# Summing squares over partitions: from a matmul with a folded identity to copies on GpSimd and a reduction on VectorE

## The chip, the cores and the metric

The kernel runs on one core of one Trainium2 chip. The metric is the device time of one execution in microseconds (us), the median of the runs made; lower is better.

## What is computed

For each of 128 samples `x[b]` (128 channels by 1024 positions), a subject `s = itok[b]` picks one of eight 128x128 matrices and one of eight bias rows. The reference, cut to what matters:

```python
w = weights[subjects]; b = bias[subjects]
out = einsum('bct,bcd->bdt', x, w) + b[:, :, None]            # (B, 128, 1024)
mean = mean(out, -1); var = mean(square(out - mean), -1)
xn = (out - mean) * rsqrt(var + 1e-5) * ln_weight + ln_bias
y = einsum('bsk,ok->bso', xn, sign(weight))
result = x + y * max(abs(weight)) * gamma + beta
```

All inputs and outputs are float32. The number that this case is about is `rsqrt(var + 1e-5)`, one for each of the 128 rows of each sample.

## The kernel before, in words

The signs of the 1024x1024 weight are turned by TensorE once and stay in SBUF as `signT`. Then there is one window for each sample b, and the samples are pipelined over the engines. No planner orders the work: each engine has its own program, written out by hand as a loop unrolled by four windows (two on GpSimd), and each runs strictly in its order, with semaphore waits between engines.

For one sample:

- SyncE loads `x[b]` into one of four slots of `xs`. The load for sample b+4 is issued behind the store of sample b, which waits for VectorE's `ys`.
- ScalarE (`centre`) sums `x` over positions (`x_copy`, `x_mean_neg`) and writes the centred `xc`.
- TensorE (`project`) multiplies `xc` with the subject's matrix, eight blocks of 128 columns, into `h_ps`. The result lies turned: `h[p, k*128 + d]` is position `k*128 + p` of row d. The sum over positions that the variance needs is therefore a sum over the 128 partitions p and over the eight blocks k.
- VectorE (`take_h`) adds the bias and writes `h`.
- ScalarE (`scale_and_square`) scales `h` by the norm's weights into `hw` (eight instructions), rounds it to `hi` (`high_part`), and squares `h` into `sq`.
- VectorE (`low_part`) writes `lo = hw - hi`.
- TensorE (`large_product`) multiplies `hi` and `lo` with `signT`: 32 matmuls of 512 columns into one of two halves of `big_ps`.
- VectorE (`scale_product`) reads `big_ps`, scales it by `rstd` (one number per partition) and `out_gain`; `shift_x` adds the constant shift to `xs`; `add_x` adds both into `ys`.

The way from `sq` to `rstd` before the change: on VectorE `sum_chunks` reduces `sq` in 32x32 blocks that are turned on the way (L409), so that `sq_turn[g*32 + d, k*4 + q]` is the sum over the 32 partitions of group g for row `q*32 + d` in block k. What is left is the sum over the four groups g and the eight blocks k. `sum_chunks` splits `sq_turn` into a rounded part and a rest (L414, L416, into `sq_split`), and TensorE (`sum_squares`, L288) multiplies both with `fold`, a 128x128 matrix of four by four 32x32 identities, so that all four groups hold the sum over the groups, in `var_ps`. VectorE (`variance`, L425) multiplies by `own_mean`, which keeps for each partition the columns of its own group, and sums them into `var_eps`. GpSimd (`inverse_deviation`, L572) raises this to the power -0.5, into `rstd`.

The order of work in window i, which the change touches:

- TensorE: `project(i+1)`, `sum_squares(i)`, `large_product(i)`.
- VectorE: `scale_product(i-1)`, `take_h(i+1)`, `add_x(i-1)`, `variance(i)`, `shift_x(i+1)`, `low_part(i+1)`, `sum_chunks(i+1)`.
- ScalarE: `centre(i+2)`, `scale_and_square(i+1)`.
- GpSimd: `inverse_deviation(i)`, and nothing else in the loop.

Ahead of the loop GpSimd makes the identity (L557 to L560) and finds the largest absolute weight over all partitions (L564). VectorE builds `fold` and `own_mean` (L437 to L446). In the start-up VectorE's order is `variance(0)` (L506), `low_part(1)` (L507), `sum_chunks(1)` (L508), and then the windows. In its first window it has two more instructions, `shift_x(0)` and `shift_x(1)`. The last sample's large product (`last_large_product`) goes in two halves of 512 columns.

Of the kernel before, what the change touches and what calls it, by code (L numbers as in the profile page):

```python
# [28 lines left out]

# [7 lines left out]
B, C, T = 128, 128, 1024  # L37
S = 8
P = 128
K = T // P  # L40
HALF = 512
Q = 32
EPS = 1e-5
# [3 lines left out]
def adaln_ffn(nc, x, subject, bias, cond_w, weight, gamma, beta, ln_w, ln_b, out):  # L47
# [4 lines left out]
    with ctx:  # L52
# [37 lines left out]
        var_eps = sb("var_eps", [P, 2])  # L90
# [3 lines left out]
        fold = sb("fold", [P, P], f32r)  # L94
        fold_row = sb("fold_row", [P, Q])
        own_mean = sb("own_mean", [P, 2 * T // Q])
        own_row = sb("own_row", [P, P // Q])
        sq_turn = sb("sq_turn", [P, T // Q])
        sq_split = sb("sq_split", [P, 2, 2, T // Q], f32r)
        var_own = sb("var_own", [P, 2 * T // Q])  # L100

# [3 lines left out]
        var_ps = ps("var_ps", [P, HALF])  # L105
# [16 lines left out]
        fold_made = sem("fold_made")  # L122
# [18 lines left out]
        sq_high = sem("sq_high")  # L141
        sq_split_done = sem("sq_split_done")
        var_done = sem("var_done")
        var_eps_done = sem("var_eps_done")
# [51 lines left out]
        def _(act):  # L196
# [27 lines left out]
            def scale_and_square(b, par, steady, first=False):  # L224
# [13 lines left out]
                nc.scalar.activation(sq[:], h[:, par, :], ACT.Square).then_inc(squared, 1)  # L238
# [31 lines left out]
        def _(pe):  # L270
# [11 lines left out]

            def sum_squares(b, par, first=False):

                pe.wait_ge(sq_split_done, b + 1)
                if not first:
                    pe.wait_ge(var_eps_done, b)
                nc.tensor.matmul(var_ps[:, par * 2 * T // Q:(par + 1) * 2 * T // Q], fold[:],  # L288
                                 sq_split[:, par, :, :].rearrange("p a n -> p (a n)"),
                                 start=True, stop=True).then_inc(var_done, 1)  # L290
# [46 lines left out]
            pe.wait_ge(fold_made, 3)  # L337

            def window(i, u, steady):
                project(i + 1, (u + 1) % 2)  # L340
                sum_squares(i, u % 2, first=not steady and i == 0)
                large_product(i, u % 2, steady or i >= 1)
# [6 lines left out]
            for u in range(UNROLL):  # L349
# [3 lines left out]
                sum_squares(i, u % 2)  # L353
# [7 lines left out]
        def _(dve):  # L361
# [73 lines left out]

            dve.wait_ge(const_made, 3)
# [119 lines left out]
        def _(pool):  # L556
# [18 lines left out]
            for b in range(2):  # L575
                inverse_deviation(b, b, False)
# [25 lines left out]
```

## Time and profile before

| | |
|---|---|
| median of 3 runs | 1214.71 us (1214.57 to 1215.71) |
| profiled execution, its own time | 1214.16 us |
| its span, first to last instruction | 1212.3 us |
| mean granted TensorE clock | 0.999 of full speed |
| TensorE busy (PE) | 1194.9 us, 99% of the span |
| TensorE weight loads (PEld) | 1025.6 us, 85% |
| VectorE (DVE) | 997.3 us, 82% |
| ScalarE (ACT) | 902.2 us, 74% |
| GpSimd (POOL) | 186.6 us, 15% |

Times are in us unless they are marked ns. PE is TensorE's matmuls; their ends are modelled by the profiler, so that neighbouring matmuls overlap in the records and a busy PE is not one at its peak. Spacings from start to start are the safer measure. Spans on GpSimd are rough. "L288" is line 288 of the kernel. In a row "out<-in" names what is written and what is read, "xN" is the number of instructions in it, and what stands in square brackets is the idle time of the engine just before the row and what ended it.

### The profile page before, as it was taken

To read this page: it belongs to the slowest core of one execution; us is meant where nothing else is said; L and a number is where in the kernel's file an instruction comes from. 1 tells how busy PE (TensorE), PEld (TensorE's weight loads), DVE (VectorE), ACT (ScalarE), POOL (GpSimd) and SP (SyncE) were. 2 spreads that over 40 slices of the span, in tenths; PEclk is the share of its full clock that TensorE was granted. 3 is DMA by queue.
4 is the path that set the end of the run, shared out by engine and by line. 5 is a ranking of instruction groups with operands and counts; after the bars stand their busy time and mean duration, and the time that the engine had idled before them with its cause. 6 is when DMAs were issued, how large, how long until landed. Compare 5 with 4: busy or idle time off the path is not lost.

```text
span 1212.3 us, 20908 instructions
## 1 busy us (share of the span) xinstructions
PE 1194.9 (99%) x6368; PEld 1025.6 (85%) x6369; DVE 997.3 (82%) x1311; ACT 902.2 (74%) x1802; POOL 186.6 (15%) x136
## 2 busy tenths in 40 slices
PE   6999999999999999999999999999999999999998
PEld 5888888888888888888888888888888888888887
DVE  7888888888888888888888888887888888888886
ACT  6677777777777777777777777777777777777773
POOL 0111111111111111111111111111111111111111
PEclk9999999999999999999999999999999999999999
DMA  7223322332332332233233223323323322332331
GB/s 278 70 105 112 130 104 104 132 110 104 120 122 104 108 134 104 104 127 115 104 117 125 104 104 134 108 104 123 119 104 113 129 104 104 132 110 104 121 122 69
DMA packets 41723, 140.65 MB, mean 116 GB/s; under 512 B 6385, under 2 KB 7410, under 8 KB 41714
## 3 DMA queue, kind: packets, MB, share of 16 engines
q1 hardware_dynamic: 39632, 140.53, 32.4%
q10 hardware_dynamic: 2082, 0.01, 0.1%
q8 instruction: 5, 0.08, 0.0%
q14 instruction: 4, 0.03, 0.0%
HBM read 73.41 MB, written 67.11 MB: 116 GB/s over the span
## 4 chain that ended last, share of the span: by engine, by line
PE 95%; DVE 2%; ACT 1%; issue 1%; DMA 1%; POOL 0%; SPq 0%; DVEq 0%; ACTq 0%
PE big_ps L308 76%; PE h_ps L278 18%; DMA w_rows<-in_L_ffn_weight 1%; DVE signT L433 0%; DVE h L387 0%; PE var_ps L288 0%; ACT hw L230 0%; DVE lo L403 0%; DVE sq_turn L409 0%; ACT hi L222 0%; DVE xs L395 0%; ACT w_sign L243 0%; DVE scaled L498 0%; DVE ys L376 0%; PE big_ps L330 0%
## 5 line engine op out<-in xcount | busy, mean ns | idle before, releaser
L308 PE MATMUL big_ps<-signT,hi 128*128 128x512 f32 x2064 | 651.8, 396 | 2.1 <-DVE signT L433 2.1
L308 PE MATMUL big_ps<-signT,lo 128*128 128x512 f32 x2064 | 638.9, 390 | 0.0
L308 PEld LDWEIGHTS big_ps<-signT,lo 128*128 128x128 f32 x2064 | 387.7, 188 | 84.1
L308 PEld LDWEIGHTS big_ps<-signT,hi 128*128 128x128 f32 x2064 | 378.3, 188 | 74.5 <-DVE signT L433 2.3
L230 ACT ACTIVATE hw<-h,lnw_t 128x128 f32<-128x128 f32 x1024 | 314.2, 390 | 135.6 <-DVE h L387 135.6
L572 POOL TENSOR_TENSOR rstd<-var_eps,neg_half 128x1 f32<-128x1 f32 x128 | 185.5, 1449 | 983.4 <-DVE var_own L425 976.6
L403 DVE TENSOR_TENSOR lo<-hw,hi 128x1024 fp32r<-128x1024 f32 x129 | 158.0, 1225 | 151.3 <-ACT hi L222 151.3
L278 PEld LDWEIGHTS h_ps<-subj_w,xc 128*128 128x128 f32 x2048 | 249.3, 192 | 9.9
L278 PE MATMUL h_ps<-subj_w,xc 128*128 x2048 | 249.9, 275 | 0.0
L207 ACT ACTIVATE x_copy<-xs 128x1024 f32<-128x1024 f32 x128 | 135.3, 1057 | 140.4 <-DMA xs<-in_x 140.4
L387 DVE TENSOR_TENSOR h<-h_ps,bias_dev 128x1024 f32<-128x1024 f32 x128 | 156.5, 1222 | 30.0 <-PE h_ps L278 30.0
L367 DVE SCALAR_TENSOR_TENSOR scaled<-big_ps,rstd,out_gain 128x1024 f32<-128x1024 f32 x127 | 162.5, 1280 | 12.1 <-issue 10.7
L409 DVE TRANSPOSE_TENSOR_REDUCE sq_turn<-sq 128x32 f32<-128x1024 f32 x128 | 158.4, 1238 | 0.0
L395 DVE TENSOR_TENSOR xs<-xs,out_shift 128x1024 f32<-128x1024 f32 x128 | 156.3, 1222 | 0.0
L376 DVE TENSOR_TENSOR ys<-scaled,xs 128x1024 f32<-128x1024 f32 x127 | 154.5, 1216 | 0.0
L215 ACT ACTIVATE xc<-xs,x_mean_neg 128x1024 f32<-128x1024 f32 x128 | 147.3, 1151 | 6.5
L222 ACT ACTIVATE hi<-hw 128x1024 fp32r<-128x1024 f32 x129 | 136.9, 1061 | 4.0
L238 ACT ACTIVATE sq<-h 128x1024 f32<-128x1024 f32 x128 | 133.7, 1045 | 0.0
L288 PE MATMUL var_ps<-sq_split,fold 128*128 128x64 f32 x128 | 35.5, 278 | 2.1 <-DVE sq_split L416 2.1
L210 ACT ACTIVATE x_mean_neg<-x_sum 128x1 f32<-128x1 f32 x128 | 26.0, 203 | 4.0
L416 DVE TENSOR_TENSOR sq_split<-sq_turn,sq_split 128x32 fp32r<-128x32 f32 x128 | 24.6, 192 | 4.4
L425 DVE SCALAR_TENSOR_TENSOR var_own<-var_ps,own_mean 128x64 f32<-128x64 f32 x128 | 28.0, 218 | 0.0
(33 smaller groups left out, 136.3 us busy)
## 6 DMA issues: line engine op xcount, KB each, us to landing
xs<-in_x SPq DMA_DIRECT2D x128, 512.0 KB, 3.7
out<-ys SPq DMA_DIRECT2D x127, 512.0 KB, 2.9
w_rows<-in_L_ffn_weight SPq DMA_DIRECT2D x8, 512.0 KB, 8.0
subj_w<-in_L_cond_weights SPq DMA_DIRECT2D x1, 512.0 KB, 12.7
bias_dev<-in_fside_8xS SPq DMA_DIRECT2D x1, 512.0 KB, 13.5
out_gain<-in_L_ffn_gamma SPq DMA_DIRECT2D x1, 512.0 KB, 8.8
out_shift<-in_L_ffn_beta SPq DMA_DIRECT2D x1, 512.0 KB, 9.6
out<-ys SPq DMA_DIRECT2D x2, 256.0 KB, 2.0
```

The source lines that it names most:

```text
L215: nc.scalar.activation(xc[:, par, :], xs[:, u % UNROLL, :], ACT.Identity, bias=x_mean_neg[:, par:par + 1]).then_inc(centred, 1)
L222: nc.scalar.activation(hi[:, par, :], hw[:, par, :], ACT.Copy).then_inc(hi_done, 1)
L230: last = nc.scalar.activation(hw[:, par, k * P:(k + 1) * P], h[:, par, k * P:(k + 1) * P], ACT.Copy, scale=lnw_t[:, k:k + 1])
L278: last = nc.tensor.matmul(h_ps[:, k * P:(k + 1) * P], xc[:, par, k * P:(k + 1) * P], subj_w[:, bass.ds(s, 1), :].rearrange("c a d -> c (a ...
L308: return nc.tensor.matmul(big_ps[:, par, o:o + HALF], part[:, par, k * P:(k + 1) * P], signT[:, k, o:o + HALF], start=(k == 0 and part is hi),
L367: nc.vector.scalar_tensor_tensor(scaled[:], big_ps[:, par, :], rstd[:, par:par + 1], out_gain[:], ALU.mult, ALU.mult).then_inc(big_read, 1)
L376: nc.vector.tensor_tensor(ys[:, u % 2, :], scaled[:], xs[:, u % UNROLL, :], ALU.add)\
L387: nc.vector.tensor_tensor(h[:, par, :].rearrange("p (k d) -> p k d", k=K), h_ps[:].rearrange("p (k d) -> p k d", k=K), bias_dev[:, bass.ds ...
L395: nc.vector.tensor_tensor(xs[:, u % UNROLL, :], xs[:, u % UNROLL, :], out_shift[:], ALU.add).then_inc(shifted, 1)
L403: nc.vector.tensor_tensor(lo[:, par, :], hw[:, par, :], hi[:, par, :].bitcast(f32), ALU.subtract).then_inc(lo_done, 1)
L409: nc.vector.tensor_reduce(sq_turn[:], sq[:].rearrange("p (n d) -> p n d", d=Q), AX.X, ALU.add, apply_transpose=True).then_inc(sq_turned, 1)
L572: nc.gpsimd.tensor_tensor(rstd[:, par:par + 1], var_eps[:, par:par + 1], neg_half[:], ALU.pow).then_inc(rstd_done, 1)
```

## The change

TensorE's `sum_squares`, its tile `var_ps`, and all that served it alone (`fold`, `own_mean`, `sq_split`, and their making) are gone. In their place:

- ScalarE's squaring also divides by 1024 (`scale=1/32` ahead of the square).
- GpSimd's new `gather_squares` copies the four groups of `sq_turn` side by side into the 32 partitions of `sq_side`: four copies of 32 partitions by 32 elements, with the blocks k innermost. The 33rd column holds the epsilon, which a memset writes once.
- VectorE's `variance` is one reduction of `sq_side` (32 partitions, 4 by 33 elements) to `var_side` (32 by 4). It waits for GpSimd's gather.
- GpSimd's `inverse_deviation` raises 32 by 4 numbers to the power -0.5 into `rstd_side`, and then spreads them over the four groups of `rstd` with four copies of 32 by 1 element.

GpSimd's order in the loop becomes `inverse_deviation(i)`, `gather_squares(i+1)`. TensorE's window becomes `project(i+1)`, `large_product(i)`. VectorE's order stays, with `sum_partitions` (the turned reduction alone) in the place of `sum_chunks`. ScalarE's order stays.

The core of the diff:

```diff
-                nc.scalar.activation(sq[:], h[:, par, :], ACT.Square).then_inc(squared, 1)
+                nc.scalar.activation(sq[:], h[:, par, :], ACT.Square, scale=1.0 / math.sqrt(T))\
+                  .then_inc(squared, 1)
...
-            def sum_squares(b, par, first=False):
-
-                pe.wait_ge(sq_split_done, b + 1)
-                if not first:
-                    pe.wait_ge(var_eps_done, b)
-                nc.tensor.matmul(var_ps[:, par * 2 * T // Q:(par + 1) * 2 * T // Q], fold[:],
-                                 sq_split[:, par, :, :].rearrange("p a n -> p (a n)"),
-                                 start=True, stop=True).then_inc(var_done, 1)
...
             def window(i, u, steady):
                 project(i + 1, (u + 1) % 2)
-                sum_squares(i, u % 2, first=not steady and i == 0)
                 large_product(i, u % 2, steady or i >= 1)
...
-            def sum_chunks(b, par, steady):
+            def sum_partitions(b, first=False):
 
                 dve.wait_ge(squared, b + 1)
+                if not first:
+                    dve.wait_ge(sq_gathered, b)
                 nc.vector.tensor_reduce(sq_turn[:], sq[:].rearrange("p (n d) -> p n d", d=Q),
                                         AX.X, ALU.add, apply_transpose=True).then_inc(sq_turned, 1)
-                dve.wait_ge(sq_turned, b + 1)
-                if steady:
-                    dve.wait_ge(var_done, b - 1)
-                nc.vector.tensor_copy(sq_split[:, par, 0, :], sq_turn[:]).then_inc(sq_high, 1)
-                dve.wait_ge(sq_high, b + 1)
-                nc.vector.tensor_tensor(sq_split[:, par, 1, :], sq_turn[:],
-                                        sq_split[:, par, 0, :].bitcast(f32), ALU.subtract)\
-                  .then_inc(sq_split_done, 1)
-
-            def variance(b, par, steady):
-
-                dve.wait_ge(var_done, b + 1)
-                if steady:
-                    dve.wait_ge(rstd_done, b - 1)
-                nc.vector.scalar_tensor_tensor(var_own[:], var_ps[:, par * 2 * T // Q:(par + 1) * 2 * T // Q],
-                                               T * EPS / (2 * K), own_mean[:], ALU.add, ALU.mult,
-                                               accum_out=var_eps[:, par:par + 1])\
-                  .then_inc(var_eps_done, 1)
+
+            def variance(b, first=False):
+
+                dve.wait_ge(sq_gathered, b + 1)
+                if not first:
+                    dve.wait_ge(rstd_side_done, b)
+                nc.vector.tensor_reduce(var_side[:], sq_side[:], AX.X, ALU.add).then_inc(var_done, 1)
...
+            nc.gpsimd.memset(sq_side[:, :, T // Q:], EPS).then_inc(eps_made, 1)
+            pool.wait_ge(eps_made, 1)
+
+            def gather_squares(b, first=False):
+
+                pool.wait_ge(sq_turned, b + 1)
+                if not first:
+                    pool.wait_ge(var_done, b)
+                pool.sem_inc(gather_begun, 1)
+                for g in range(NQ):
+                    last = nc.gpsimd.tensor_copy(
+                        sq_side[:, :, g * K:(g + 1) * K].rearrange("d q k -> d k q"),
+                        sq_turn[g * Q:(g + 1) * Q, :].rearrange("d (k q) -> d k q", k=K))
+                last.then_inc(sq_gathered, 1)
+
             def inverse_deviation(b, par, steady):
 
-                pool.wait_ge(var_eps_done, b + 1)
+                pool.wait_ge(var_done, b + 1)
+                if steady:
+                    pool.wait_ge(rstd_done, b)
+                nc.gpsimd.tensor_tensor(rstd_side[:], var_side[:], neg_half[0:Q, :].broadcast_to([Q, NQ]),
+                                        ALU.pow).then_inc(rstd_side_done, 1)
+                pool.wait_ge(rstd_side_done, b + 1)
                 if steady:
                     pool.wait_ge(big_read, b)
-                nc.gpsimd.tensor_tensor(rstd[:, par:par + 1], var_eps[:, par:par + 1], neg_half[:],
-                                        ALU.pow).then_inc(rstd_done, 1)
-
-            for b in range(2):
-                inverse_deviation(b, b, False)
-            with pool.Fori(1, B // 2) as g:
-                for par in range(2):
-                    inverse_deviation(2 * g + par, par, True)
+                pool.sem_inc(spread_begun, 1)
+                for q in range(NQ):
+                    last = nc.gpsimd.tensor_copy(rstd[q * Q:(q + 1) * Q, par:par + 1], rstd_side[:, q:q + 1])
+                last.then_inc(rstd_done, 1)
+
+            gather_squares(0, first=True)
+            inverse_deviation(0, 0, False)
+            gather_squares(1)
+            with pool.Fori(0, B // 2 - 1) as g:
+                for b in (1, 2):
+                    inverse_deviation(2 * g + b, b % 2, True)
+                    gather_squares(2 * g + (b + 1))
+            inverse_deviation(B - 1, 1, True)
```

## Rows read from the trace of the kernel before

**Rows 1.** The page: busy times, and the chain that ended last, by engine.

```profile
PE 1194.9 (99%) x6368; PEld 1025.6 (85%) x6369; DVE 997.3 (82%) x1311; ACT 902.2 (74%) x1802; POOL 186.6 (15%) x136
PE 95%; DVE 2%; ACT 1%; issue 1%; DMA 1%; POOL 0%; SPq 0%; DVEq 0%; ACTq 0%
```

**Rows 2.** Groups by line and shape: busy us, mean ns of one, idle before.

```profile
L288 PE MATMUL var_ps<-sq_split,fold 128*128 128x64 f32 x128 | 35.5, 278 | 2.1 <-DVE sq_split L416 2.1
...
L425 DVE SCALAR_TENSOR_TENSOR var_own<-var_ps,own_mean 128x64 f32<-128x64 f32 x128 | 28.0, 218 | 0.0
```

**Rows 3.** Waits: us in total, times, longest. TensorE's whole, VectorE's from 61 to 1192.

```profile
PE var_ps L288 <- DVE sq_split L416: 2.1, 2, 1.6
...
DVE lo L403 <- ACT hi L222: 147.9, 123, 1.2
...
DVE h L387 <- PE h_ps L278: 29.5, 91, 0.3
```

**Rows 4.** Timeline, weight loads where the projection ends in a steady window.

```profile
603.96 0.19 PEld L278 LDWEIGHTS h_ps<-subj_w,xc 128*128 128x128 f32 x1
604.07 0.19 PEld L288 LDWEIGHTS var_ps<-sq_split,fold 128*128 128x128 f32 x1
...
604.18 0.30 PEld L308 LDWEIGHTS big_ps<-signT,hi 128*128 128x128 f32 x2
```

**Rows 5.** The same in the start-up, where no sum of squares stands between.

```profile
23.62 0.30 PEld L278 LDWEIGHTS h_ps<-subj_w,xc 128*128 128x128 f32 x2
...
23.85 0.30 PEld L308 LDWEIGHTS big_ps<-signT,hi 128*128 128x128 f32 x2
```

**Rows 6.** Timeline of one steady window, VectorE and GpSimd.

```profile
601.28 1.24 DVE L409 TRANSPOSE_TENSOR_REDUCE sq_turn<-sq 128x32 f32<-128x1024 f32 x1
...
602.88 1.28 DVE L367 SCALAR_TENSOR_TENSOR scaled<-big_ps,rstd,out_gain 128x1024 f32<-128x1024 f32 x1
...
604.49 1.22 DVE L387 TENSOR_TENSOR h<-h_ps,bias_dev 128x1024 f32<-128x1024 f32 x1 [0.33 <-PE h_ps L278]
...
605.63 1.22 DVE L376 TENSOR_TENSOR ys<-scaled,xs 128x1024 f32<-128x1024 f32 x1
...
606.90 1.22 DVE L395 TENSOR_TENSOR xs<-xs,out_shift 128x1024 f32<-128x1024 f32 x1
...
607.07 1.46 POOL L572 TENSOR_TENSOR rstd<-var_eps,neg_half 128x1 f32<-128x1 f32 x1 [7.73 <-DVE var_own L425]
...
609.33 1.22 DVE L403 TENSOR_TENSOR lo<-hw,hi 128x1024 fp32r<-128x1024 f32 x1 [1.20 <-ACT hi L222]
```

**Rows 7.** GpSimd: the power by itself (ns min/median/max), and two start-up groups.

```profile
L572 POOL TENSOR_TENSOR rstd<-var_eps,neg_half x128: 548/1463/1470, 41.6 to 1203.2; 128x1 f32<-128x1 f32 x128
...
L560 POOL TENSOR_SCALAR_AFFINE_SELECT ident<-ident 128x128 bf16<-128x128 bf16 x1 | 0.3, 292 | 0.5 <-POOL ident L558 0.5
...
L557 POOL MEMSET neg_half<- 128x1 f32 x1 | 0.1, 99 | 0.3 <-POOLq L591 0.3
```

**Rows 8.** Timeline of the start-up: VectorE, TensorE and GpSimd.

```profile
38.28 1.22 DVE L403 TENSOR_TENSOR lo<-hw,hi 128x1024 fp32r<-128x1024 f32 x1
...
41.36 0.71 PE L308 MATMUL big_ps<-signT,hi 128*128 128x512 f32 x2
...
41.58 0.59 POOL L572 TENSOR_TENSOR rstd<-var_eps,neg_half 128x1 f32<-128x1 f32 x1 [6.74 <-issue]
...
42.31 1.28 DVE L367 SCALAR_TENSOR_TENSOR scaled<-big_ps,rstd,out_gain 128x1024 f32<-128x1024 f32 x1 [1.22 <-POOL rstd L572]
...
58.82 1.23 DVE L403 TENSOR_TENSOR lo<-hw,hi 128x1024 fp32r<-128x1024 f32 x1 [1.84 <-ACT hi L222]
...
61.70 0.30 PE L288 MATMUL var_ps<-sq_split,fold 128*128 128x64 f32 x1
```

**Rows 9.** Timeline of the last two windows: TensorE's sum of squares.

```profile
1192.47 0.28 PE L288 MATMUL var_ps<-sq_split,fold 128*128 128x64 f32 x1
...
1200.58 0.30 PE L288 MATMUL var_ps<-sq_split,fold 128*128 128x64 f32 x1 [0.46 <-DVE sq_split L416]
```

More of the change, by code:

```diff
@@ L30 @@
+import math
 from contextlib import ExitStack
@@ L42 @@
 Q = 32
+NQ = P // Q
 EPS = 1e-5
@@ L89, in adaln_ffn @@
         sq = sb("sq", [P, T])
-        var_eps = sb("var_eps", [P, 2])
         rstd = sb("rstd", [P, 2])
@@ L93, in adaln_ffn @@
         ys = sb("ys", [P, 2, T])
[L94 to L97, printed above, removed]
         sq_turn = sb("sq_turn", [P, T // Q])
-        sq_split = sb("sq_split", [P, 2, 2, T // Q], f32r)
-        var_own = sb("var_own", [P, 2 * T // Q])
+        sq_side = sb("sq_side", [Q, NQ, T // Q + 1])
+        var_side = sb("var_side", [Q, NQ])
+        rstd_side = sb("rstd_side", [Q, NQ])
         big_ps = ps("big_ps", [P, 2, T])
         h_ps = ps("h_ps", [P, T])
-        var_ps = ps("var_ps", [P, HALF])
         turn_ps = [big_ps[:, n // 2, (n % 2) * HALF:(n % 2 + 1) * HALF].bitcast(bf16)
@@ L121, in adaln_ffn @@
         const_made = sem("const_made")
-        fold_made = sem("fold_made")
+        eps_made = sem("eps_made")
         signed = sem("signed")
@@ L140, in adaln_ffn @@
         sq_turned = sem("sq_turned")
-        sq_high = sem("sq_high")
-        sq_split_done = sem("sq_split_done")
+        gather_begun = sem("gather_begun")
+        sq_gathered = sem("sq_gathered")
+        spread_begun = sem("spread_begun")
         var_done = sem("var_done")
-        var_eps_done = sem("var_eps_done")
+        rstd_side_done = sem("rstd_side_done")
         rstd_done = sem("rstd_done")
@@ L336, in _ @@
             large_product(-1, 1, False, with_projection_of_0=True)
-            pe.wait_ge(fold_made, 3)
             def window(i, u, steady):
                 project(i + 1, (u + 1) % 2)
-                sum_squares(i, u % 2, first=not steady and i == 0)
                 large_product(i, u % 2, steady or i >= 1)
@@ L352, in _ @@
                     project(i + 1, (u + 1) % 2)
-                sum_squares(i, u % 2)
                 if i + 1 < B:
@@ L434, in keep @@
                   .then_inc(kept, 1)
-            dve.wait_ge(const_made, 3)
-            nc.vector.tensor_reduce(fold_row[:], ident[:].rearrange("p (q d) -> p d q", d=Q), AX.X, ALU.add)\
-              .then_inc(fold_made, 1)
-            nc.vector.tensor_reduce(own_row[:], ident[:].rearrange("p (q d) -> p q d", d=Q), AX.X, ALU.add)\
-              .then_inc(fold_made, 1)
-            dve.wait_ge(fold_made, 1)
-            nc.vector.tensor_copy(fold[:].rearrange("p (q d) -> p q d", d=Q),
-                                  fold_row[:].rearrange("p (a d) -> p a d", a=1).broadcast_to([P, P // Q, Q]))\
-              .then_inc(fold_made, 1)
-            dve.wait_ge(fold_made, 2)
-            nc.vector.tensor_scalar(own_mean[:].rearrange("p (n q) -> p n q", q=P // Q),
-                                    own_row[:].rearrange("p (a q) -> p a q", a=1)
-                                    .broadcast_to([P, 2 * K, P // Q]), 1.0 / T, None, ALU.mult)\
-              .then_inc(fold_made, 1)
             dve.wait_ge(lnb_loaded, 16)
@@ L485, in _ @@
             low_part(0, 0, False)
-            sum_chunks(0, 0, False)
+            sum_partitions(0, first=True)
             block_max(7)
@@ L503, in _ @@
               .then_inc(shift_step, 1)
-            dve.wait_ge(fold_made, 4)
-            variance(0, 0, False)
+            variance(0, first=True)
             low_part(1, 1, True)
-            sum_chunks(1, 1, False)
+            sum_partitions(1)
             dve.wait_ge(shift_step, 1)
@@ L517, in window @@
                 add_x(i - 1, u - 1, stores)
-                variance(i, u % 2, steady or i >= 2)
+                variance(i)
                 shift_x(i + 1, u + 1)
                 low_part(i + 1, (u + 1) % 2, True)
-                sum_chunks(i + 1, (u + 1) % 2, True)
+                sum_partitions(i + 1)
             for i in range(1, UNROLL):
@@ L534, in _ @@
                 add_x(i - 1, u - 1, (i - 1) // 2)
-                variance(i, u % 2, True)
+                variance(i)
                 if i + 1 < B:
@@ L538, in _ @@
                     low_part(i + 1, (u + 1) % 2, True)
-                    sum_chunks(i + 1, (u + 1) % 2, True)
+                    sum_partitions(i + 1)
             dve.wait_ge(rstd_done, B)
```

## The prediction, made before the kernel was run

> **What bounds the kernel now.** I read the page first. TensorE is busy for 99% of the span and holds 95% of the chain that ended last [rows 1], so what counts is how closely its instructions follow each other. Then the waits: apart from the first few windows and the last, TensorE waits for nobody; the sum of squares waited twice in the whole run, 2.1 us together, 1.6 of it once in the start-up [rows 3]. Then the spacing in a steady window. The sum of squares of sample 3 starts at 61.70 and that of sample 126 at 1192.47, 123 windows apart: (1192.47 - 61.70) / 123 = 9.193 us a window [rows 8, 9]. The other engines follow TensorE: in each of these 123 windows VectorE waits 1.2 us for `hi` before `lo`, and in most of them 0.3 us for the projection before `h` [rows 3]. So a gain on TensorE turns into time, as long as the others can follow.
>
> **TensorE's part.** The change takes one weight load and one 64-column matmul out of each window. The record of that matmul is 278 ns [rows 2], but records overlap, so it is not the price. From weight load to weight load: the projection's last at 603.96, the fold at 604.07, the large product's first at 604.18, so 0.22 us from the projection to the large product [rows 4]. The start-up has the same passage without a sum of squares: the last two of the projection's loads start at 23.62 and one spacing of 0.11 later, 23.73, and the large product's first at 23.85, so 0.12 us [rows 5]. The pair costs 0.22 - 0.12 = 0.10 us, or 0.11 by the step from 604.07 to 604.18. I take 0.105.
>
> The page "TensorE: Matmul & The Clock Gate" of the Trainium skill, section "Wait — 56ns, not 53.3ns?", has back-to-back matmuls at columns / 2.4 GHz plus about 2.5 ns; for 64 columns that is an estimate of 29 ns, and as a price of the whole pair it would take only 3.6 us off 123 windows. The rows show the step with its weight load at 0.10 to 0.11, and I go by them.
>
> In the 123 windows from the large product of sample 3 to that of sample 126 this gives 123 x 0.105 = 12.9 us (12.3 to 13.5).
>
> **The last window.** It has no projection, and there TensorE stands still for 0.46 us until VectorE has split the last sums [rows 9]. The large product needs only `hi` and `lo`, which are older than the split, so this wait goes with the pair: 0.46 + 0.105 = 0.57 us, a little more if the records' overlap hides a part of the wait; I take 0.6. The last `rstd` is not in the way. Without a projection the window is 8.11 us from 1192.47 to 1200.58 [rows 9], 7.65 of it for the pair and the 32 matmuls of the large product, so VectorE needs `rstd` for the first half of the last product some 3.8 us after that product starts. The gather is then done, and `scaled`, `ys`, the reduction, a lone power and four small copies take about 1.3 + 1.2 + 0.3 + 0.6 + 0.4 = 3.8. If they are a few tenths late, the second half's 3.8 us hide it.
>
> **VectorE's part.** It loses the cast and the subtraction between `sq_turn`, which ends at 601.28 + 1.24 = 602.52, and `scaled` at 602.88: 0.36 us [rows 6]. It loses the variance's 218 ns [rows 2] and its accumulator read and gains a reduction of 4 x 33 elements on 32 partitions. The turned reduction moves 1024 elements in 1.24 us [rows 6]; the 64-element instruction takes 0.22; so 132 elements are between 0.22 and 0.32 us, the same as what went. In sum it gains about 0.3 us a window, which is worth nothing by itself, since it waits for others [rows 3]; it is cover for the rest. The loop that VectorE and ScalarE make together, with no TensorE in it, is `h` at 604.49, `lo` at 609.33 to 610.55, the turned reduction to 611.7, `scaled` of 1.28 to 613.0, and `h` again: 8.5 us [rows 6]. TensorE's new period is 9.193 - 0.105 = 9.09. They can follow, with 0.55 us to spare. Dividing by 1024 on ScalarE is an operand of an instruction that is there anyway: nothing.
>
> **GpSimd's part.** No row shows a copy on GpSimd. The nearest are a memset of one element at 99 ns and the select over 128 elements at 292 ns [rows 7]; a copy of 32 or of 1 element lies between 0.1 and 0.3 us. I take 0.2 for the gather's and 0.1 for the spread's. The power is a case of its own. Alone it takes 548 ns, and in the loop 1463 [rows 7]: there it starts at 607.07, 0.17 us into VectorE's `xs` (606.90 to 608.12), and ends at 608.53, 0.41 behind it [rows 6]. VectorE's instructions with two tensors in SBUF keep GpSimd off until they end. The page "SBUF — State Buffer" of the Trainium skill, section "SBUF: two separate sides", states this as an exclusive lock on a shared port pair, held for the whole instruction by whoever starts first; the trace agrees, 1.46 us against 0.55. Four powers per partition in place of one cost between 0.55 and, if it goes by elements, 4 x 0.55 = 2.2 us; half of the 548 is likely to be fixed, and I take 1.0.
>
> Laid on the window [rows 6]: the gather starts at 602.6 and its four copies take 0.8 (0.4 to 1.2). Before `ys` at 605.63 there is no instruction with two SBUF tensors, so it ends by 603.8, 3 us ahead of the variance at 606.85. The power is held behind `xs` until 608.12 and ends at about 609.0; two of the four spreading copies pass before `lo` at 609.33, and the others may have to wait for its end at 610.55. They end at 610.9. `scaled` reads `rstd` at 611.75 at the earliest and could take it as late as 612.3. So 0.85 us are left, 1.4 before it costs anything. Queued behind VectorE's new wait for the gather are `xs`, `lo` and the next reduction, which have the 1.2 us in front of `lo` to give; nothing is lost there. Were the cover gone, each further 0.1 us of lateness would cost 0.1 x 125 = 12.5 us. The loop's two semaphore increments and the waits lie on GpSimd's queue, idle for 7.7 us of each window [rows 6].
>
> **The start-up.** GpSimd's first power starts at 41.58 though `var_eps` was there long before: it sat 6.74 us in "issue" [rows 8], right behind the sum over all partitions, as if its code had to be brought back. The new gather of sample 0 stands behind the same step. Today that costs only 1.22 us before the first `scaled` at 42.31 [rows 8]. Now VectorE's variance(0) waits for the gather, and queued behind it is `lo` of sample 1, for which TensorE waits. Memset and gather 41.5 to 42.4, variance to 42.7, `lo` 1.22 to 44.0 instead of 39.5 (38.28 + 1.22): the large product of sample 1 starts at 44.05 instead of 41.36, 2.7 late, and `scaled(0)` behind `lo` and the turned reduction at 45.2, 2.9 late. TensorE gets part of it back: the 1.6 us that it waited for the split of sample 2 [rows 3] go with the split, since only `lo` is still needed. `lo` of sample 3 now ends at 60.05 [rows 8] and will end 2.9 later, at 63.0; the large product of sample 3 starts then, at 63.1, in place of 61.70 + 0.13 = 61.83. Loss: 1.3 us. From there the 8.5 us loop catches up and TensorE sets the pace.
>
> **Sum.** 1214.16 (the profiled execution's own time; 1.9 of it lie outside its span, and I leave them as they are) + 1.3 - 12.9 - 0.6 = 1202.0. The median of the runs stands 0.55 above that execution, which makes 1202.5 us.
>
> **Rivals.**
>
> A. As above, with the first gather behind the 6.74 us: 1202.5, and 1201.9 to 1203.1 by 0.10 or 0.11 a window; with a start-up of 1 us more or less 1201 to 1204. Chance 0.58.
>
> B. The copies need no code that is gone, and only the power waits. Then gather, variance and `lo` of sample 1 go at their old times, the power is where it is today or 1 us later, and TensorE's start-up gains about 0.6 us instead of losing 1.3: 1202.5 - 1.9 = 1200.6. For it: memsets ran at the start with no such wait. Against: the wait may come before whatever is next. Chance 0.22.
>
> C. Only the matmul's columns are saved, as the section quoted above has it, the weight load being hidden beside the projection. In terms of rows: the step would shrink from 0.11 to 0.08, by 0.03. 123 x 0.03 = 3.7; 1214.7 + 1.3 - 3.7 - 0.6 = 1211.7. Against it stand the 0.12 us of [rows 5]. Chance 0.05.
>
> D. Slower: the spread ends too late and `scaled` waits for `rstd` in each window. Place: between the end of `xs` and `scaled`. It decides from where the spread ends after 612.3: the four copies held behind `lo` then have 1.75 us, 0.44 each. The select's 0.29 is below that and a copy at the 0.55 of a lone power above it; a power of 2.2 us ends at 610.3 and would not do it alone, as it would push only the copies behind `lo`. At 0.55 a copy the spread ends at 610.55 + 2.2 = 612.75, 0.45 late: 0.45 x 125 = 56 us, less 12: 1214.7 + 56 - 12 = 1259. Just past the point it eats a part of the gain: 0.05 us a window makes 1208.5. That copies between partition groups are dearer than any row here speaks for it; chance 0.12, a third of it below 1208.5.
>
> E. GpSimd's instructions hold off VectorE's in turn, and VectorE loses more than its 0.55 us. The gather lies before `ys` and the spread before `lo`; for a loss one of them must delay both by over 0.5. It ends near no change, 1212 to 1217. Chance 0.03.
>
> **How the numbers follow.** The likeliest is A. A and B hold 0.80; their own range is 1199.5 to 1204. The range goes further up, to 1208.5, for the start of D. About 0.2% is what a measurement of this kernel can tell from no change, 2.4 us, so below 1212.3 counts as faster: A, B, C and a third of D, 0.58 + 0.22 + 0.05 + 0.04 = 0.89, which I cut to 0.87 as C lies at the edge; the same 0.04; slower 0.09.
>
> **What would show each step right or wrong.** In the changed kernel's profile: weight loads at the projection's end 0.12 us apart from those of the large product, and 9.09 us a window on TensorE (C: 9.16). The large product of sample 3 near 63 (A) or 61.2 (B), and the first gather near 41.5 or near 35. VectorE still waiting for `hi` before `lo` and for `h_ps` before `h`; D would show as a wait of `scaled` for GpSimd in every window, and `h` no longer waiting. The gather's four copies within 1.2 us of each other, the spread ending before `scaled`. The power behind the end of `xs`. The prediction is wrong if VectorE's wait for GpSimd appears in steady windows, or if the window shrinks by less than 0.08.

## The result, and the profile after

The changed kernel takes 1201.26 us (median of 4 runs, 1200.52 to 1202.01) against 1215.05 before, a ratio of 0.9886 with a 95% interval of 0.9869 to 0.9903. Forecast were 1202.5 us and faster. The total hides two misses that nearly cancel in the profiled execution: the 123 steady windows gave 1.8 us more than forecast, and the start-up took 2.0 us more.

The page of the changed kernel: busy times, and the chain that ended last by engine, the lines that answer to [rows 1].

```profile
PE 1180.7 (98%) x6240; PEld 1012.9 (84%) x6241; DVE 960.0 (80%) x923; ACT 901.8 (75%) x1802; POOL 573.0 (48%) x1161
...
PE 96%; DVE 1%; issue 1%; ACT 1%; DMA 1%; POOL 0%; SPq 0%; DVEq 0%; POOLq 0%; ACTq 0%
```

GpSimd's busy time tripled, from 186.6 to 573.0 us, and it holds nothing of the chain. TensorE still sets the pace. Its timeline at the large products of sample 3 and of sample 126:

```profile
65.11 0.71 PE L298 MATMUL big_ps<-signT,hi 128*128 128x512 f32 x2
...
1181.13 0.71 PE L298 MATMUL big_ps<-signT,hi 128*128 128x512 f32 x2
```

They are 1116.02 us apart, 9.073 a window, against 9.193 before [rows 8, 9]. So the execution of 1200.0 us span, against 1212.3, comes apart in three:

| part | before | after | difference | forecast |
|---|---|---|---|---|
| start to the large product of sample 3 | 61.83 | 65.11 | +3.3 | +1.3 |
| 123 windows | 1130.75 | 1116.02 | -14.7 | -12.9 |
| large product of sample 126 to the end | 19.7 | 18.9 | -0.8 | -0.6 |

The weight loads at the projection's end, in answer to [rows 4]:

```profile
609.26 0.30 PEld L277 LDWEIGHTS h_ps<-subj_w,xc 128*128 128x128 f32 x2
...
609.48 0.30 PEld L298 LDWEIGHTS big_ps<-signT,hi 128*128 128x128 f32 x2
```

The last load of the projection starts one spacing of 0.11 behind 609.26, at 609.37, so it is 0.11 us to the large product, where it was 0.22.

VectorE's and GpSimd's timeline of one window, in answer to [rows 6]:

```profile
600.83 1.23 DVE L374 TENSOR_TENSOR h<-h_ps,bias_dev 128x1024 f32<-128x1024 f32 x1 [0.61 <-PE h_ps L277]
...
603.10 0.27 DVE L406 TENSOR_REDUCE var_side<-sq_side 32x4 f32<-32x132 f32 x1
603.30 1.20 DVE L382 TENSOR_TENSOR xs<-xs,out_shift 128x1024 f32<-128x1024 f32 x1
...
603.45 1.92 POOL L549 TENSOR_TENSOR rstd_side<-var_side,neg_half 32x4 f32<-32x4 f32 x1 [3.24 <-DVE var_side L406]
...
605.56 1.81 POOL L556 COPY rstd<-rstd_side 32x1 f32<-32x1 f32 x4 [0.19 <-POOL rstd_side L549]
605.67 1.23 DVE L390 TENSOR_TENSOR lo<-hw,hi 128x1024 fp32r<-128x1024 f32 x1 [1.16 <-ACT hi L220]
...
608.01 1.28 DVE L354 SCALAR_TENSOR_TENSOR scaled<-big_ps,rstd,out_gain 128x1024 f32<-128x1024 f32 x1
608.24 1.05 POOL L539 COPY sq_side<-sq_turn 32x32 f32<-32x32 f32 x4 [0.87 <-DVE sq_turn L398]
```

To be seen: the power is stretched while `xs` runs, the spread while `lo` runs, and the spread is still done at 605.56 + 1.81 = 607.37, 0.64 us before `scaled` wants it. The gather's four copies take 1.05 us and are over more than 2 us before the next variance. `h` now waits 0.61 us for the projection where it waited 0.33: VectorE's cover has grown, as TensorE's window shrank by less than VectorE's own work did.

The start-up, in answer to [rows 8], and how much of TensorE's clock was granted behind it (columns: stretch, its length, PE busy, PEclk, DMA share, GB/s):

```profile
34.91 0.38 POOL L526 PARTITION_ALL_REDUCE w_max_all<-w_max_row  x1 [33.16 <-DVE w_max_row L453]
...
35.52 1.57 POOL L539 COPY sq_side<-sq_turn 32x32 f32<-32x32 f32 x4 [0.23 <-POOL sq_side L529]
...
43.84 1.05 POOL L549 TENSOR_TENSOR rstd_side<-var_side,neg_half 32x4 f32<-32x4 f32 x1 [6.75 <-issue]
...
46.03 1.28 DVE L354 SCALAR_TENSOR_TENSOR scaled<-big_ps,rstd,out_gain 128x1024 f32<-128x1024 f32 x1 [4.88 <-POOL rstd L556]
...
53.10 1.21 DVE L390 TENSOR_TENSOR lo<-hw,hi 128x1024 fp32r<-128x1024 f32 x1
...
54.41 0.70 PE L298 MATMUL big_ps<-signT,hi 128*128 128x512 f32 x2 [2.96 <-issue]
```

```profile
54.00:56.00 2.00, 1.59 (x7) 0.96 0.86 297
56.00:58.00 2.00, 2.00 (x6) 0.50 0.00 0
58.00:60.00 2.00, 2.00 (x8) 0.68 0.00 0
60.00:62.00 2.00, 2.00 (x10) 1.00 0.61 229
```

The first gather did not wait. It ran at 35.52, right behind PARTITION_ALL_REDUCE and the memset of the epsilon. The power did: 6.75 us, counted from the end of the gather at 37.09. The first `scaled` came 3.7 us later than before, `lo` of sample 2 ended at 54.31, and TensorE stood still for 2.96 us ahead of the large product that needs it. Behind this gap the granted clock was at first still 0.96 (54 to 56 us), then 0.50, the lower of the two levels (1.2 GHz), from 56 to 58, and 1.00 again from 60 on: that large product took 63.41 - 54.41 = 9.0 us from its start to the next projection, where one in a steady window takes 7.4.

GpSimd's queue has a record that marks where the wait begins. It belongs to the power's line (two records: their length in ns, then the starts of the first and the last in us):

```profile
L549 POOLq MODIFY_POOL_CONFIG  x2: 1/1/1, 37.1 to 37.1; - x2
```

It stands at the end of the gather. In the kernel before, the same record of the power (L572) stands at 34.8, the end of PARTITION_ALL_REDUCE. That instruction and the select that makes the identity have such a record too, at 1.7 and at 1.4 us in both kernels; memsets and copies have none. (PARTITION_ALL_REDUCE takes the largest weight over all partitions here. The prediction and the expectations call it the sum over all partitions; below it is the reduction over all partitions.)

### The profile page after: what moved, and what is told of

Same layout as the page of the kernel before. It is cut to its first block, busy times and chain, and to the rows that moved or that the text cites. A ratio compares the mean times of both kernels' runs of the same rounds, so it can differ in the third digit from the quotient of the medians.

```text
span 1200.0 us, 21483 instructions
## 1 busy us (share of the span) xinstructions
PE 1180.7 (98%) x6240; PEld 1012.9 (84%) x6241; DVE 960.0 (80%) x923; ACT 901.8 (75%) x1802; POOL 573.0 (48%) x1161
## 4 chain that ended last, share of the span: by engine, by line
PE 96%; DVE 1%; issue 1%; ACT 1%; DMA 1%; POOL 0%; SPq 0%; DVEq 0%; POOLq 0%; ACTq 0%
PE big_ps L298 77%; PE h_ps L277 19%; DMA w_rows<-in_L_ffn_weight 1%; DVE signT L411 0%; ACT hw L228 0%; DVE h L374 0%; ACT hi L220 0%; DVE lo L390 0%; ACT w_sign L242 0%; DVE scaled L461 0%; POOL rstd_side L549 0%; PE big_ps L320 0%; DVE w_max L422 0%; SPq L168 0%; DVE out_gain L456 0%
## 5 line engine op out<-in xcount | busy, mean ns | idle before, releaser
L549 POOL TENSOR_TENSOR rstd_side<-var_side,neg_half 32x4 f32<-32x4 f32 x128 | 239.7, 1873 | 420.2 <-DVE var_side L406 413.5
L556 POOL COPY rstd<-rstd_side 32x1 f32<-32x1 f32 x512 | 212.1, 414 | 40.2 <-POOL rstd_side L549 24.6
L539 POOL COPY sq_side<-sq_turn 32x32 f32<-32x32 f32 x512 | 120.1, 235 | 125.9 <-DVE sq_turn L398 109.9
L382 DVE TENSOR_TENSOR xs<-xs,out_shift 128x1024 f32<-128x1024 f32 x128 | 153.9, 1203 | 0.0
L406 DVE TENSOR_REDUCE var_side<-sq_side 32x4 f32<-32x132 f32 x128 | 34.7, 271 | 0.0
```

The source lines that it names most:

```text
L382: nc.vector.tensor_tensor(xs[:, u % UNROLL, :], xs[:, u % UNROLL, :], out_shift[:], ALU.add).then_inc(shifted, 1)
L549: nc.gpsimd.tensor_tensor(rstd_side[:], var_side[:], neg_half[0:Q, :].broadcast_to([Q, NQ]), ALU.pow).then_inc(rstd_side_done, 1)
L556: last = nc.gpsimd.tensor_copy(rstd[q * Q:(q + 1) * Q, par:par + 1], rstd_side[:, q:q + 1])
```

## The experiments

All are edits of the changed kernel, timed beside the kernel before. Run again among them, the changed kernel gave 1200.99 us (0.9882, 0.9866 to 0.9897).

### after_again: the changed kernel once more

> The changed kernel itself, beside the next three on the same chip: 1201.3 within 1 us. It also shows whether TensorE's low clock early in the start-up (0.74 of full speed from 20 to 30 us in the first profile) belongs to the kernel or to that execution: if it belongs to the execution, the first large product is here back at the times of the kernel before.

1200.99 us. The granted clock from 20 to 30 us was 1.00 where the first profile had 0.74, and the second projection started at 30.31, as before the change, and not at 31.36. So about 1 us of the first profile's start-up belonged to that execution. The large product of sample 3 started at 64.64, still 2.8 us later than before the change: the power's wait was 7.26 us instead of 6.75, and the gap of TensorE ahead of the large product of sample 2 was 3.6 us instead of 3.0.

### The price of the pair on TensorE

```diff
+        idle_ps = ps("idle_ps", [P, HALF])
...
             def window(i, u, steady):
                 project(i + 1, (u + 1) % 2)
+                nc.tensor.matmul(idle_ps[:, 0:64], signT[:, 0, 0:P], signT[:, 0, 0:64], start=True, stop=True)
                 large_product(i, u % 2, steady or i >= 1)
```

> The changed kernel with one idle weight load and matmul of 64 columns put back on TensorE between the projection and the large product in 124 windows; it reads signT, waits for nothing and nobody reads what it writes. If the gain in the steady windows is the price of the pair alone, by the step from load to load 0.10 to 0.12 us, this costs 124 x 0.12 = 15 us (12.4 to 15): about 1215 to 1216. If only the matmul's columns count (0.03 us), it costs 3.7 us: 1205. If the gain came in good part from dropped waits of TensorE on VectorE's split, it costs clearly less than 12.

> As pair_back, with 16 columns in place of 64. If the price is the weight load's and the columns come on top of it, 48 columns less at 2.4 GHz save 0.02 us a window: 124 x 0.09 to 0.10 = 11 to 12.5 us over the changed kernel, about 1213. If the price goes by the columns alone, it falls to a quarter of that of pair_back. If it is one fixed step whatever the columns, it equals pair_back.

> As pair_back, with 128 columns. Measured so far, from load to load over 109 windows: 0.093 us a window for 64 columns and 0.120 for 16. If one weight load and its matmul take a fixed step of about 0.11 as long as the columns are few, as the projection's records with their 128 columns do (0.11 each), this costs 0.11 to 0.12 us a window, 13.6 to 14.9 in all: 1214.5 to 1216. If each further column costs from 64 on, 64 more add 0.027: 0.12 as well, and pair_512 tells them apart.

> As pair_back, with 512 columns. A matmul of the large product takes 0.227 us from start to start, so if the step is the larger of a fixed 0.11 and the columns' own time, this costs 0.22 to 0.23 a window: 124 x 0.225 = 28 us, about 1229. If columns come on top of a fixed 0.11, it costs 0.11 + 0.21 = 0.32: 40 us, about 1241.

The weight loads of the projection, each time in two windows 109 apart, for 64 columns and then for 16:

```profile
108.50 1.98 PEld L278 LDWEIGHTS h_ps<-subj_w,xc 128*128 128x128 f32 x16
...
1107.66 1.98 PEld L278 LDWEIGHTS h_ps<-subj_w,xc 128*128 128x128 f32 x16
```

```profile
109.97 1.98 PEld L278 LDWEIGHTS h_ps<-subj_w,xc 128*128 128x128 f32 x16
...
1112.04 1.98 PEld L278 LDWEIGHTS h_ps<-subj_w,xc 128*128 128x128 f32 x16
```

| columns put back | median us | ratio to before, interval | us a window | more than 9.073 |
|---|---|---|---|---|
| none (after_again) | 1200.99 | 0.9882 (0.9866 to 0.9897) | 9.073 | |
| 16 | 1216.03 | 1.0000 (0.9991 to 1.0010) | 9.193 | 0.120 |
| 64 | 1212.52 | 0.9975 (0.9964 to 0.9987) | 9.167 | 0.093 |
| 128 | 1215.56 | 1.0003 (0.9994 to 1.0013) | 9.193 | 0.120 |
| 512 | 1228.15 | 1.0104 (1.0089 to 1.0120) | 9.300 | 0.227 |

The times agree with the windows: 124 x 0.120 = 14.9 us above 1200.99 is 1215.9 for 16 columns, 124 x 0.093 = 11.5 is 1212.5 for 64. Three things follow. As long as the columns are few, the price does not go by them: 16 columns cost what 128 do, 64 somewhat less, and only 512 cost their own time (a matmul of the large product takes 0.227 us from start to start). The rival that only the matmul's columns count (0.03 us) is out. And the steady gain is the pair: put back with 16 or 128 columns it takes the whole 0.120 us again, with 64 columns 0.093 of it. That TensorE's waits had a share is unlikely, since it had none in the steady windows of the kernel before [rows 3].

The page "TensorE: Matmul & The Clock Gate" of the Trainium skill, section "Wait — 56ns, not 53.3ns?", gives columns / 2.4 GHz plus about 2.5 ns from one back-to-back matmul to the next, and no less than about 25 ns; by that rule 16 columns would be an estimate of 25 ns. The runs show 120 ns for a matmul with a weight load of its own, and they decide.

What stays open is why 64 columns cost 0.093 here and 0.120 in the kernel before. In both the step from load to load is 0.11; the rest of the window is 7.16 us here and 7.19 there. My expectations were missed for both: 64 columns cost 11.5 us where 12.4 to 15 were expected, and 16 columns cost more than 64 and not less.

### spread2 and spread3: how much cover GpSimd has

The edit of spread2; spread3 has `range(2)` in its first line.

```diff
+                for n in range(1):
+                    for q in range(NQ):
+                        nc.gpsimd.tensor_copy(spare[q * Q:(q + 1) * Q, n:n + 1], rstd_side[:, q:q + 1])
                 for q in range(NQ):
                     last = nc.gpsimd.tensor_copy(rstd[q * Q:(q + 1) * Q, par:par + 1], rstd_side[:, q:q + 1])
```

> The changed kernel with four more copies of 32 by 1 element on GpSimd ahead of the four that spread rstd, into a spare tile. In the changed kernel's trace the loop from h over the power and the spread to scaled and h again is 7.9 us long where TensorE's window is 9.07, and four lone copies take 0.83 us: 8.7 us, still shorter. So no change: 1201.3 within 1 us, with the wait of h for the projection down from 0.6 to about 0.4. The rival: GpSimd's copies are at the edge already, or hold off VectorE's instructions on the port that they share; then each window grows by up to 0.8 us, up to 100 us in all.

> As spread2 with eight more copies, 1.66 us. The loop is then 9.5 to 9.6 us long and longer than TensorE's 9.07: 0.45 to 0.5 us a window, 125 x 0.45 to 0.5 = 56 to 62 us more, about 1257 to 1263; scaled waits for GpSimd in each window and h no longer waits for the projection. If the spread had more cover than I read from the trace, it stays near 1201.

spread2 takes 1203.25 us (0.9893, 0.9876 to 0.9909), 2.3 above after_again, with the steady window unchanged: loads of the projection at 109.94 and at 1108.01, 110 windows later, 9.073. In the profiled executions 1.9 of it lie in the start-up, where the spread is on the path: the projection that is loaded from 62.71 on in after_again is loaded from 64.57 on. The waits of the whole run show what the four copies used up (us in total, times, longest):

```profile
DVE scaled L355 <- POOL rstd L560: 44.8, 127, 6.0
DVE h L375 <- PE h_ps L278: 33.5, 123, 0.3
```

`scaled` now waits about 0.3 us for GpSimd in each window and `h` 0.3 for the projection in place of 0.6 (0.4 was expected), and still the window is not longer. So a wait of `scaled` for `rstd` is not yet a loss; the loss begins when `h` no longer waits for TensorE.

spread3 takes 1269.91 us (1.0444, 1.0427 to 1.0461). Its timeline, `scaled` in two neighbouring windows:

```profile
604.85 1.28 DVE L355 SCALAR_TENSOR_TENSOR scaled<-big_ps,rstd,out_gain 128x1024 f32<-128x1024 f32 x1 [1.17 <-POOL rstd L560]
...
614.42 1.28 DVE L355 SCALAR_TENSOR_TENSOR scaled<-big_ps,rstd,out_gain 128x1024 f32<-128x1024 f32 x1 [1.17 <-POOL rstd L560]
```

The window is 9.57 us, in the 9.5 to 9.6 expected, and `scaled` waits 1.17 in each. That is 0.50 x 127 = 63 of the 69 us. Most of the rest lies in the last window: TensorE stands still for 2.04 us ahead of the last product, and its clock is 0.66 of full speed from 1255 to 1260 us. From the first weight load of the last projection to the end it is 26.3 us, 20.8 in after_again. The loop over GpSimd was thus 1.2 us shorter than TensorE's window (1.66 - 0.50): four more copies (0.83 us) fit, eight (1.66) do not. What rival D describes does happen, 1.2 us beyond the changed kernel.

The start-up of spread3 holds one more thing: TensorE's gap ahead of the large product of sample 2 is 3.64 us there, longer than in the first profile, and the granted clock stays 1.00 behind it; that product takes 7.3 us and not 9.0. So the length of the gap alone does not tell whether the clock falls.

### variance_later: what stretches the power

```diff
-                variance(i)
                 shift_x(i + 1, u + 1)
+                variance(i)
                 low_part(i + 1, (u + 1) % 2, True)
```

> The changed kernel with the variance behind the shift of x on VectorE (in the loop and the start-up). If the power takes 1.87 us in the loop because the shift, with two tensors in SBUF, keeps GpSimd off, it now takes about 1.0 us, its time alone; it starts 1.2 us later, and the spreading copies then wait for lo to end, so rstd comes at about the same time or a few tenths later and the time does not change: 1201.3 within 1 us. The rival, that a power on 32 by 4 elements takes 1.9 us by itself in the loop: it would end 0.8 us later, and lo or the copies behind it with it.

1201.65 us (0.9884, 0.9869 to 0.9899): no change. The power by itself, ns min/median/max:

```profile
L549 POOL TENSOR_TENSOR rstd_side<-var_side,neg_half x128: 996/997/1918, 44.4 to 1192.0; 32x4 f32<-32x4 f32 x128
```

Its median fell from 1877 to 997 ns by nothing but standing behind `xs` in place of beside it. So a power on 32 by 4 elements takes 1.0 us, and the rest was VectorE's instruction with two tensors in SBUF. This shows what the trace alone had only suggested.

### gather_first, no_library, no_idle_power: the start-up

gather_first moves the reduction over all partitions behind the first gather (and so behind the memset of the epsilon):

```diff
-            pool.wait_ge(w_max_step, K + 1)
-            nc.gpsimd.partition_all_reduce(w_max_all[:], w_max_row[:], P, bass.bass_isa.ReduceOp.max)\
-              .then_inc(w_max_done, 1)
-
             nc.gpsimd.memset(sq_side[:, :, T // Q:], EPS).then_inc(eps_made, 1)
...
+            gather_squares(0, first=True)
+            pool.wait_ge(sq_gathered, 1)
+
+            pool.wait_ge(w_max_step, K + 1)
+            nc.gpsimd.partition_all_reduce(w_max_all[:], w_max_row[:], P, bass.bass_isa.ReduceOp.max)\
+              .then_inc(w_max_done, 1)
+
...
-            gather_squares(0, first=True)
             inverse_deviation(0, 0, False)
```

> The changed kernel with the first gather ahead of the sum over all partitions on GpSimd (L526), with a wait of GpSimd for its own gather between them. If the start-up loss is the 6.75 us for which the power stands in issue, counted from the instruction before it, that time now begins at 35.3 in place of 37.1: the first rstd and the first scaled come 1.8 us earlier, TensorE's gap ahead of the large product of sample 2 shrinks from 3.0 to 1.2 us, and its clock may not fall behind it: 1.8 to 3 us less, 1198.3 to 1199.5. The rival: the wait belongs to the sum over all partitions or ends at a fixed time; then nothing changes.

1203.24 us (0.9902, 0.9887 to 0.9917): 2.2 slower than after_again, where 1.8 to 3 faster was expected. GpSimd's timeline, and the records in its queue:

```profile
32.05 1.07 POOL L535 COPY sq_side<-sq_turn 32x32 f32<-32x32 f32 x4 [30.24 <-DVE sq_turn L398]
38.68 0.38 POOL L544 PARTITION_ALL_REDUCE w_max_all<-w_max_row  x1 [5.56 <-issue]
46.01 1.05 POOL L552 TENSOR_TENSOR rstd_side<-var_side,neg_half 32x4 f32<-32x4 f32 x1 [6.95 <-issue]
...
L544 POOLq MODIFY_POOL_CONFIG  x2: 1/1/1, 33.0 to 33.1; - x2
...
L552 POOLq MODIFY_POOL_CONFIG  x2: 83/83/83, 39.0 to 39.0; - x2
```

Now there are two such waits, and the first `scaled` comes at 48.20, 2.6 us later than in after_again. The reduction over all partitions, which used to start the moment its input was there, sat 5.56 us behind the gather, and the power 6.95 behind the reduction. Each wait has its record, at 33.0 and at 39.0, where the instruction ahead ends. In the changed kernel nothing stands ahead of the reduction for 33 us, its record is at 1.7 us, and a wait of this length would be over long before its input is there. I read the two waits as an exchange of GpSimd's code, once to the reduction and once back. The rows show the records and the waits, not what is loaded. The page "GPSIMD Engine Reference" of the Trainium skill, section "2.1 Instruction dispatch", puts the first call to a freshly loaded kernel at about 6 us with no instruction of its own in the profile; the waits here are 5.56 to 7.26 us.

no_library takes the reduction over all partitions out and finds the largest weight as the change finds the variance, shown here in its parts on VectorE and GpSimd. It also moves the first gather ahead of this and variance(0) ahead of `out_gain`, and runs one idle power at the start:

```diff
+            nc.vector.tensor_copy(w_max_wide[:], w_max_row[:].broadcast_to([P, Q])).then_inc(w_max_step, 1)
+            dve.wait_ge(w_max_step, K + 2)
+            nc.vector.tensor_reduce(w_max_group[:], w_max_wide[:].rearrange("p (n d) -> p n d", d=Q),
+                                    AX.X, ALU.max, apply_transpose=True).then_inc(w_max_step, 1)
+            take_h(1, 1, False)
+            dve.wait_ge(w_max_gathered, 1)
+            nc.vector.tensor_reduce(w_max_one[:], w_max_side[:], AX.X, ALU.max).then_inc(w_max_step, 1)
+            variance(0, first=True)
...
-            pool.wait_ge(w_max_step, K + 1)
-            nc.gpsimd.partition_all_reduce(w_max_all[:], w_max_row[:], P, bass.bass_isa.ReduceOp.max)\
-              .then_inc(w_max_done, 1)
...
+            gather_squares(0, first=True)
...
+            pool.wait_ge(w_max_step, K + 3)
+            for g in range(NQ):
+                last = nc.gpsimd.tensor_copy(w_max_side[:, g:g + 1], w_max_group[g * Q:(g + 1) * Q, :])
+            last.then_inc(w_max_gathered, 1)
+            pool.wait_ge(w_max_step, K + 4)
+            for g in range(NQ):
+                last = nc.gpsimd.tensor_copy(w_max_all[g * Q:(g + 1) * Q, :], w_max_one[:])
+            last.then_inc(w_max_done, 1)
```

> The changed kernel without GpSimd's sum over all partitions: the largest weight is found with a turned reduction on VectorE, four copies on GpSimd, a reduction, and four copies back; one idle power is run right at the start, and variance(0) stands ahead of out_gain. If the start-up loss is the 6.75 us behind the sum over all partitions, it is gone: the first scaled near 42 to 43 in place of 46.0, no gap of TensorE ahead of the large product of sample 2 (3.0 us), and no low clock behind it (about 1.2 us): 4 to 5 us less, about 1196.5 to 1197.5. The rival: the copies and the longer way of the maximum delay out_gain and all behind it by 2 us; then the gain is 1 to 2 us only.

1196.04 us (0.9842, 0.9829 to 0.9856): 5.0 below after_again and 19.6 below the kernel before. Its power and the large product of sample 2:

```profile
36.05 1.01 POOL L575 TENSOR_TENSOR rstd_side<-var_side,neg_half 32x4 f32<-32x4 f32 x1
...
50.15 0.71 PE L305 MATMUL big_ps<-signT,hi 128*128 128x512 f32 x2
```

The first power is 7.8 us earlier, the first `scaled` stands at 41.56 in place of 46.03, TensorE has no gap, and its clock is 1.00 in every stretch from 20 to 65 us. The large product of sample 3 starts at 59.34, 5.8 us earlier than in the first profile of the change. The run changes the order as well as the reduction, and no run parts the two. By the rows of the first profile the order should count for little: without the wait the power could follow variance(0) at 38.9, and with the spread it would end at 40.9, an estimate, where VectorE is busy until 41.15 anyway.

no_idle_power is no_library with the idle power at the start taken away again:

```diff
-            nc.gpsimd.memset(warm[:], 1.0).then_inc(warmed, 1)
-            pool.wait_ge(warmed, 1)
-            nc.gpsimd.tensor_tensor(warm[:], warm[:], neg_half[:], ALU.pow).then_inc(warmed, 1)
```

> The kernel no_library (1196.0) without the idle power at the start. If GpSimd has to fetch code for its first power wherever that stands, behind the instruction ahead of it, the first power waits 6.8 us from 36.0 on: it starts at 42.8, the first scaled at 44.9 in place of 41.6, lo of sample 2 ends at 53.1 in place of 49.8, and TensorE, ready at 50.15, stands for 2.9 us with a low clock behind: 3 to 4 us more, 1199 to 1200. If the fetching came only from the sum over all partitions, which is gone here, nothing changes: 1196.0.

1196.12 us (0.9840, 0.9827 to 0.9854), the same. Its first power:

```profile
37.08 1.01 POOL L571 TENSOR_TENSOR rstd_side<-var_side,neg_half 32x4 f32<-32x4 f32 x1
```

There is no wait in issue and no MODIFY_POOL_CONFIG on the power's line, so my expectation fell: the power needs no exchange of its own, not even behind the select that makes the identity. Of this kernel's instructions only the reduction over all partitions brings the wait, to it and back from it. This is the simpler of the two versions that beat both kernels.

## Why the prediction was right or wrong, point by point

**What bounds it: right.** TensorE was the bound and stayed it; spread3 shows how near GpSimd was to taking its place.

**The pair's price: a little too small.** 0.105 us a window was forecast, 0.120 measured, 14.7 us for 12.9. The mechanism was right, up to the 0.027 us that the run with 64 columns leaves open. The mis-sized term is the step, read from a start-up passage in rows of 0.01 us. From load to load the difference is 0.22 - 0.11 = 0.11, and the other 0.01 lies inside the large product. A difference of two long averages would have been the better measure, and only the changed kernel could give it. Rival C was refuted by the runs with 16 to 512 columns.

**The last window: the number right, one term too small.** -0.8 for -0.6. From the start of `scaled` to the end of the spread it took 4.8 us and not 3.8: the sum puts the power at 0.6, where the part on GpSimd takes 1.0, and the copies at 0.4, where they take 0.83. VectorE's first half waited 2.1 us for `rstd`. The second half's cover held, as forecast.

**VectorE's part: right.** The reduction takes 271 ns (0.22 to 0.32 forecast), `h` still waits for the projection and `lo` for `hi` (1.16 us), and the loop without TensorE was short enough.

**GpSimd's part: right in its mechanism, copies too cheap.** The gather's copy takes 233 ns (0.2 forecast), one of the spread's 178 ns, 0.21 from start to start (0.1 forecast). The power takes 1.0 us alone, as taken. It was held behind `xs`, and the spread's later copies behind `lo`, both as read from the rows; the spread ended 0.64 us ahead of `scaled` instead of 0.85, and 0.61 more lay in the wait of `h`, 1.25 in all for the 1.4 forecast.

**The start-up: wrong.** The step that failed is "the new gather of sample 0 stands behind the same step". It does not: the memset and the copies ran at once, and the wait of 6.75 us stands ahead of the power alone. `lo` of sample 1 was therefore not late, and TensorE did not wait ahead of the large product of sample 1. This is rival B, but B had the time of the power wrong: the wait starts behind the instruction ahead, and that is now the gather, which ended at 37.09, and not the reduction, which ended at 34.84 in the kernel before. With a longer power and the spread behind it the first `scaled` came at 46.03, later than A's 45.2. The second thing missed is a term that the prediction does not have, the clock: the gap of 3 us was followed by a stretch at its lower level, which made one large product 1.6 us longer. Measured were +3.3 us (2.8 in after_again) for +1.3. The large product of sample 3 started at 65.11, where A had 63 and B 61.2.

**The sum: close by luck.** The two misses, +2.0 and -1.8, nearly cancel. The likeliest case, A with its chance of 0.58, is not what happened, and what happened of B did not take B's time. About 1.0 of the 1.2 us between 1202.5 and 1201.26 comes from the last step of the sum: the median was taken 0.55 above the profiled execution and lay 0.49 below it.

## What to carry to other kernels

Where TensorE is the bound, price a tiny matmul with a weight load of its own from start to start and not by its record or its columns: here it cost 0.09 to 0.12 us, with 16 columns as with 128. Before handing work to another engine, add up the whole loop through that engine, for here it had only 1.2 us left of 9.07. GpSimd's reduction over all partitions brought a wait of 5.6 to 7.3 us to it and another back; keep it off the start-up's path, or do the job with copies between partition groups and a turned reduction, which needed none. After a gap of TensorE look at the granted clock behind it too: it fell behind the 3 us gap of the change and added 1.6 us, and it did not fall behind one of 3.64 us in spread3.

## What the runs showed of the hardware that was not expected

- One idle pair of 64 columns cost 0.093 us a window, one of 16 or of 128 columns 0.120. Fewer columns were not cheaper.
- Copies on GpSimd between partition groups are cheap (178 ns for 32 by 1, 233 ns for 32 by 32 elements, where a memset of one element takes 99), and GpSimd at three times its busy time did not lengthen any steady window.
- The wait on GpSimd begins only behind the instruction ahead, where the MODIFY_POOL_CONFIG record stands: moving a copy from behind the reduction over all partitions to ahead of it made two waits, 5.56 and 6.95 us, out of one.
- A gap of TensorE of 2.96 us was followed by a stretch at the lower clock, one of 3.64 us at the same place in spread3 was not, and one of 2.04 us at the end of spread3 was.
